# Scatter-add into four tables: one landing wait ahead of each scatter in place of four ahead of the group

### Which function is being tuned?

```python
gate = jax.nn.silu(edge_attr @ W1.T + b1) @ W2.T + b2
ei = emb[atom_z[src]]
ej = emb[atom_z[dst]]
gate = gate + jnp.sum(ei * (ej @ adaptW.T), axis=-1, keepdims=True)
cw = jnp.where(distances < CUTOFF, 0.5 * (jnp.cos(jnp.pi * distances / CUTOFF) + 1.0), 0.0)
mj = node_mult[dst]
msg = gate * h[dst] * (cw * mj)[:, None]
agg = jax.ops.segment_sum(msg, src, num_segments=N)
tot = jax.ops.segment_sum(mj, src, num_segments=N)
```

### Which lines change?

In `scatter`, the wait for the landing of the previous transfer into table k stands directly ahead of the scatter into table k. The tick (a semaphore increment, issued where the turn's number is a register) moves with it, from one per group to four per group. The number of waits, their semaphores and their values are unchanged.

```diff
                 pool.wait_ge(S.sx, n * 1 + 1)
                 for k in range(Q):
                     wait(pool, S.sc[(1 - g) * Q + k], S.scattered(it) + 16 * g)
-                tick(it)
-                for k in range(Q):
+                    tick(it)
                     pool.indirect_dma_start(aggs[k][:, :], bass.IndirectOffsetOnAxis(ap=idxs[:, g, k:k + 1], axis=0),
                                             osum[g][:, k, 0:C1], None, compute_op=ALU.add).then_inc(S.sc[g * Q + k], 16)
```

### Where does the old version spend its time?

One profiled execution on the slowest core, in us unless ns is written; L12 is line 12 of the kernel. 1 busy time (PEld: TensorE's weight loads), 2 busy tenths in 40 slices (PEclk: granted clock), 3 DMA queues, 4 the chain that ended last, 5 costly groups with the idle time before them and its releaser, 6 DMA issues. The chain is left out here.

```text
span 4315.7 us, 65548 instructions
## 1 busy us (share of the span) xinstructions
PE 2195.2 (51%) x16733; PEld 1793.9 (42%) x16734; DVE 2524.2 (58%) x6636; ACT 665.1 (15%) x1414; POOL 1852.8 (43%) x1973
## 2 busy tenths in 40 slices
PE   3667999400554555666544423345566653345530
PEld 2457999400443444444422212334455542234310
DVE  5454554687544444454469994344577753445688
ACT  1300000354111111111112220000043320000031
POOL 1267776200455555555600007777500027777300
PEclk9755555555555555666666665555555555555765
DMA  4734443211545666666433321111100011111013
GB/s 119 238 98 119 119 112 91 63 57 68 109 80 89 106 106 106 110 110 113 67 127 145 145 93 27 29 28 29 21 36 36 36 36 29 29 28 29 12 32 57
DMA packets 549950, 332.75 MB, mean 77 GB/s; under 512 B 431336, under 2 KB 484375, under 8 KB 549880
## 3 DMA queue, kind: packets, MB, share of 16 engines
q1 hardware_dynamic: 455240, 276.22, 23.4%
q0 software_dynamic: 94080, 55.29, 10.6%
q10 hardware_dynamic: 560, 0.40, 0.0%
HBM read 195.40 MB, written 136.35 MB: 77 GB/s over the span
## 5 line engine op out<-in xcount | busy, mean ns | idle before, releaser
L713 POOL DMA_INDIRECT A<-tab,idx x1176 | 1137.9, 968 | 397.9 <-issue 286.7
L805 POOL DMA_INDIRECT agg<-ACC,idxs x392 | 611.3, 1559 | 487.1 <-DMA agg<-ACC,idxs 355.4
L1743 DVE TENSOR_TENSOR ACC<-ACC,psum 128x98 f32 (+5 forms) x1176 | 358.4, 305 | 698.3 <-PE psum L1317 381.0
L1317 PE MATMUL psum<-A,oneh 128*128 128x48 bf16 x6960 | 430.7, 213 | 309.2 <-DMA A<-tab,idx 272.1
L1200 PE MATMUL psum<-A 128*128 128x49 f32 x2320 | 522.5, 414 | 69.6 <-DVE A L1729 39.9
L1200 PEld LDWEIGHTS psum<-A 128*128 128x128 f32 x2320 | 505.6, 330 | 86.5 <-DVE A L1729 58.4
L1317 PEld LDWEIGHTS psum<-A,oneh 128*128 128x128 bf16 x6960 | 344.0, 114 | 352.3 <-issue 205.8
L703 POOL COPY idx<-gsrc 128x4 int32 (+1 forms) x294 | 60.2, 205 | 855.2 <-DMA tab<-A 431.4
L1314 PE MATMUL psum<-oneb,oneh 128*128 128x1 bf16 x1160 | 179.2, 174 | 319.6 <-DMA A<-tab,idx 221.2
L1250 PE MATMUL psum<-wsm,ACC 97*128 97x96 f32 x392 | 106.2, 423 | 435.6 <-ACT ACC L976 435.6
L1298 PE MATMUL psum<-ACC,ident 128*128 128x350 f32 x448 | 165.3, 536 | 241.2 <-DMA ACC<-agg 241.2
(11 more groups left out here) (287 smaller groups left out, 3751.6 us busy)
## 6 DMA issues: line engine op xcount, KB each, us to landing
agg<-A SPq DMA_DIRECT2D x196, 200.0 KB
ACC<-agg SPq DMA_DIRECT2D x112, 350.0 KB, 5.3
A<-srcrow SPq DMA_DIRECT2D x49, 512.0 KB, 5.0
A<-tab,idx POOLq DMA_INDIRECT x1176, 2.5
tab<-ACC SPq DMA_DIRECT2D x49, 324.0 KB, 2.2
tabh<-oneh SPq DMA_DIRECT2D x28, 504.0 KB, 2.9
tab<-A SPq DMA_DIRECT2D x28, 504.0 KB, 2.9
tab<-A SPq DMA_DIRECT2D x49, 288.0 KB, 2.1
```

The costliest lines, as they stand in the source:

```text
L713: pool.indirect_dma_start(to(g * Q + k), None, table[:, :], bass.IndirectOffsetOnAxis(ap=idx[:, g, k:k + 1], axis=0)).then_inc(s_ga[g * Q ...
L805: pool.indirect_dma_start(aggs[k][:, :], bass.IndirectOffsetOnAxis(ap=idxs[:, g, k:k + 1], axis=0), osum[g][:, k, 0:C1], None, compute_op= ...
L1317: mm = pe.matmul(psum[:, 2 * g + k // 2, at:at + H], oneh[:, g * Q + k, tile[w]], gatb[:, g * Q + k, b, :], start=b == 0, stop=b == PARTS - 1)
L1743: link(V.tensor_tensor(a, a, ps, ALU.add))
```

### How long did it take before?

| | us |
|---|---|
| median of 3 runs | 4309.01 |
| lowest and highest | 4308.24, 4312.74 |
| the profiled execution: its time, its span | 4317.48, 4315.7 |
| POOL busy in the span | 1852.8 (43%) |
| DVE, PE, ACT busy in the span | 2524.2 (58%), 2195.2 (51%), 665.1 (15%) |
| scatter L805, 392 of them: POOL busy, idle before | 611.3, 487.1 |
| sum copy L996 on ACT waiting for transfers into the tables | 791.3 |

### What was expected?

The prediction took POOL's loop of four scatters plus the last landing, 10.9 us a group, as the bound; 7.4 us issue plus 0.4 us waits and ticks, taken as 8.0, saves 284 us over 98 groups: 4030 us, range 3985 to 4110.

### Faster or slower?

New time over old: 0.9251, so faster.

The changed kernel takes 3988.64 us (median of 4 runs, 3986.04 to 3991.16) against 4310.88 us for the kernel before in the same comparison: a ratio of 0.9251, 95% interval 0.9235 to 0.9267. That is 322 us less.

A forecast was written before the change was run, and what follows sets the result against it.

The forecast's parts named there:

- What bounded the stage: Second edge layer, 392 scatters in 98 groups: POOL issues four scatters, then waits for the last landing, 10.9 us a group.
- The wait is mostly over when its scatter's turn comes: POOL, second edge layer: each scatter waits for one issued about 7.4 us earlier, longer than the 6.2 us seen before.
- Then 7.4 us a group remain for issuing: POOL, second edge layer: four scatters at 1.86 us each remain of a group, 7.4 us.
- Plus 0.4 us a group for waits and ticks: POOL, between scatters: four waits stay and three ticks a group are added, perhaps 0.4 us, an estimate.
- the 284 us forecast: Second edge layer: 98 groups, each going from 10.9 to 8.0 us, save 284 us.
- the 8.0 us taken: Second edge layer: time assumed per group after the change, with some groups still waiting, 8.0 us.
- Busier DMA engines stretch the landings a little: Second edge layer: DMA share rises from 0.67 to 0.92, so landings lengthen a little and some groups wait.
- the 0.92 reckoned: Second edge layer: DMA engines' share expected after the change, 0.67 x 10.9 / 7.9 = 0.92.
- The refill of the buffers: ACT refills a buffer after scatters two groups back land, then DVE writes indices: 12.8 us for two groups, 6.4 each.
- Landings of 12 us: Rival: DMA engines nearly full, landings about 12 us, each table's wait binds, time about 4310 us; within 0.2% given 0.04.

### Why was the prediction nearly right, and which term it mis-sized?

The main cause of the measured outcome: POOL no longer stands still until the last of four scatters has landed. Its waits for landings fell from 355.4 to 27.8 us, 328 us, and the kernel became 322 us faster (ratio 0.9251, interval 0.9235 to 0.9267); 324 us of that lie between the first and the last scatter. With the four waits put back ahead of the group, and nothing else, the time was that of before (ratio 0.9998, interval 0.9989 to 1.0008). The forecast was 4030 us and the measured time is 3988.64 us, at the low edge of the stated 3985 to 4110 us: the mechanism was right, one term of its sum was not.

- *What bounded the stage: four scatters of 1.86 us and the landing of the last one, 10.9 us a group.* Right. In the changed kernel, where each scatter waits for the one four places earlier, a group took 7.6 us; with waits for the one three and two places earlier 8.2 and 9.3 us, with all four waits together 11.0. The pace follows the distance between a scatter and the landing that it waits for.
- *The wait is mostly over when its scatter's turn comes, 7.4 us after the earlier issue.* Right: 27.8 us are left, in 53 waits of at most 1.6 us, and 16 of them are the gap of 0.30 us that stands ahead of every scatter. With no wait for landings at all (four more tables, half of the sums left out) the kernel took 3983.8 us, ratio 0.9203, and the stretch from the first to the last scatter 732.5 us in place of 744.8; what the per-table waits still cost is 12 us by these stretches and about 21 us, give or take 10, by the ratios.
- *Then 7.4 us a group remain for issuing.* Right. Without landing waits the stage took 732.5 us, and 392 scatters 1.86 us apart take 729 us. POOL's issue is the new limit. With three scatters a group the stage fell from 744.8 to 676.7 us, and POOL began to wait for indices (83 us) and landings (62 us).
- *Plus 0.4 us a group for waits and ticks (semaphore increments) between scatters.* This term was mis-sized: it is nil. The gap ahead of a scatter is 0.30 us with or without a wait and a tick before it, and three more ticks a group left the time at a ratio of 0.9998. Over 98 groups 0.4 us are 39 us, which is the difference between the 284 us forecast and the 322 measured. The remaining 0.2 us up to the 8.0 us taken, for groups that still wait, was close: over 7.44 us there are 0.16 us a group, three quarters of them late landings.
- *Busier DMA engines stretch the landings a little.* Not borne out as far as it can be read. The share rose to 0.88 in the middle of the stage, near the 0.92 reckoned, and to 0.81 over all of it. The trace of the changed kernel has no landing times; but with waits for the scatter three places earlier, at a share of 0.79 in place of 0.60, landings took 5.4 and 3.3 us on average for the last scatter of a group in the first and second half of a turn, against 5.4 and 3.5 before the change. What stretches a landing is the burst of loads of edge data that SP issues once per turn. With three of its four loads cut to one partition the kernel before took 4218.0 us, ratio 0.9744, and every group idled 2.7 us where half of them had idled 4.8. The Trainium skill, "DMA: Bandwidth & Descriptors", section "Issuing engines are not separate DMA queues", says that transfers started by different engines run on the same 16 DMA engines and interleave; this run agrees.
- *The refill of the buffers (last scatter landed, sums copied, indices written, next scatter) allows 6.4 us a group.* Too short, without effect here, where a group takes 7.6 us. DVE's index write is followed by 0.96 us until POOL's scatter starts, which the sum left out, and where the groups follow each other faster DVE comes to the indices later: with three scatters a group 3.5 us after the start of ACT's copy on average, against 1.7 us in the sum. There a group took 6.9 us. How much of that is the refill, how much DVE's and TensorE's own work and how much the landing of the same table was not separated.
- *Landings of 12 us, so that the time stays at 4310 us.* Did not come about: the longest idle time for a landing was 1.6 us, 1.3 us over the usual gap, so no landing held POOL for more than 8.9 us after the start of the scatter that it waited for.

### What carries over to other kernels?

When a joint wait for several transfers stands ahead of a series of new ones, and each new one depends on only one of them, put each wait directly ahead of what needs it: a series of n issues t apart, with L from the start of an issue until POOL can go on after its landing, goes from (n - 1) t + L to the larger of n t and L (here from 3 x 1.86 + 5.3 = 10.9 to 4 x 1.86 = 7.4 us; 7.6 was measured). The change is worth the stall that the profile shows ahead of the first of the series, but no more than down to the next loop, so work out n t beside the other engines' and the buffers' loops first. Look at the spread of L too, by even and odd groups: where a distance lies close to its mean, a burst of other loads makes every second one late, and one place of distance is worth more than the mean says (8.2 us a group with three places, 7.6 with four).

### What did the runs show of the hardware?

- A wait that has nothing left to wait for and a semaphore increment between two scatters on POOL are free: the gap is 0.30 us with both between the scatters (the changed kernel), with a tick alone (no landing waits, or all waits ahead of the group) and with neither (the kernel before).
- A scatter's landing took 3.2 us at the median and up to 7.8 us in the kernel before, for 128 rows of 200 bytes, 25.6 KB. It is counted from the start of POOL's instruction, which itself takes 1.56 us. The Trainium skill, "DMA: Bandwidth & Descriptors", section "Anatomy of one DMA — SWDGE (gpsimd) path", fits about 2.0 us plus bytes / 436e3, an estimate of 2.06 us here; counted from that start the scatters of this kernel take longer, and the measurement decides.
- The DMA engines' packets filled 0.88 of a stretch of 300 us without making POOL wait for longer than 1.6 us at a time in the changed kernel; their share alone did not announce a limit.
- From the end of DVE's index write to the start of POOL's scatter that waited for it, 0.94 to 0.96 us passed in all 50 such waits of the kernel with three scatters a group.
- TensorE's mean granted clock from 1400 to 1700 us rose from 0.58 to 0.71 of full speed, a mean over stretches at its two levels of 1.2 and 2.4 GHz; its busy share in the same stretch rose from 60% to 72%. No run shows how the two hang together.
